# Last stage of a transformer kernel: GpSimd's variance chains one to two ticks later, the second feed-forward four ticks later

## The edit

The chains of GpSimd move from the front of its list for tick T to the end of the list for tick T + 1 (those of `NORM_AT`) or T + 2 (the centred ones); the first two stay at their ticks. The users of the `NORM_AT` chains (`turn_rows`, `high_rows`, `centre_rows`, `low_rows`, and `add_bias` on GpSimd) move one tick later, and the first `NORM_AT` entry one tick earlier. The second feed-forward enters two double ticks, so four ticks, later, and the pipeline has four ticks more.

```diff
-    SECOND = {p: 2 * p + 15 for p in range(NP2)}
+    SECOND = {p: 2 * p + 17 for p in range(NP2)}
...
-    NORM_AT = {(10 if w == 0 else 8 + 8 * w): w for w in range(NW)}
+    NORM_AT = {(9 if w == 0 else 8 + 8 * w): w for w in range(NW)}
...
             @block.tensor
...
-                    if T - 1 in NORM_AT:
-                        turn_rows(NORM_AT[T - 1])
+                    if T - 2 in NORM_AT:
+                        turn_rows(NORM_AT[T - 2])
...
             @block.scalar
...
-                    if T - 1 in NORM_AT:
-                        high_rows(NORM_AT[T - 1])
+                    if T - 2 in NORM_AT:
+                        high_rows(NORM_AT[T - 2])
...
             @block.vector
...
-                    if T - 1 in NORM_AT:
-                        centre_rows(NORM_AT[T - 1])
-                        low_rows(NORM_AT[T - 1])
+                    if T - 2 in NORM_AT:
+                        centre_rows(NORM_AT[T - 2])
+                        low_rows(NORM_AT[T - 2])
...
             @block.gpsimd
...
                     some = n in PAIR or n - 2 in PAIR
-                    for k, chain in enumerate(CHAINS):
-                        if chain[0] == T:
-                            inverse_root(k)
                     if T == 2:
...
                         expand(i - L_TURN + 1)
                     if some and not even:
                         scale_back(n)
-                    if T - 1 in NORM_AT:
-                        add_bias(NORM_AT[T - 1])
+                    if T - 3 in NORM_AT:
+                        add_bias(NORM_AT[T - 3])
+                    for k, chain in enumerate(CHAINS):
+                        if T == chain[0] + (0 if k < 2 else 1 + chain[3]):
+                            inverse_root(k)
```

## The computation

```python
x = x + 0.5 * L0_ffn(layernorm(x))         # routed experts
x = x + L0_attn(layernorm(x))              # causal, over the sequence
x = x + 0.5 * L0_ffn(layernorm(x))
x = x + 0.5 * L1_ffn(layernorm(x))         # the last stage of the kernel: these
x = x + L1_attn(layernorm(x))              # three lines; this attention mixes the
x = x + 0.5 * L1_ffn(layernorm(x))         # 4 sequences at each position, 16 heads of 64

def L1_ffn(x):                             # fp4 = blocks of 16 along the last axis,
    h = silu(fp4(x) @ fp4(w_gate).T) * (fp4(x) @ fp4(w_up).T)   # scaled by their maximum,
    return fp4(h) @ fp4(w_down).T          # rounded to the grid 0, .5, 1, 1.5, 2, 3, 4, 6

def layernorm(x):
    return (x - mean(x)) / sqrt(var(x) + 1e-5)
```

## Baseline

| | |
|---|---|
| time, median of 3 runs | 2032.9 us (2028.83 to 2039.56) |
| the profiled execution's own time | 2027.84 us |
| its span in the profile | 2025.9 us |
| TensorE matmul, busy | 1604.6 us (79%) |
| VectorE, busy | 1249.7 us (62%) |
| ScalarE, busy | 1019.7 us (50%) |
| GpSimd, busy | 694.3 us (34%) |
| mean granted TensorE clock | 0.898 |
| last stage, from its first chain to the end | 1207 us to 2026 us of the span |

### One profiled run, no edit

One profiled execution on the slowest core, in us unless ns is written; L12 is line 12 of the kernel. 1 busy time (PEld: TensorE's weight loads), 2 busy tenths in 40 slices (PEclk: granted clock), 3 DMA queues, 4 the chain that ended last, 5 costly groups with the idle time before them and its releaser, 6 DMA issues. The chain is left out here.

```text
span 2025.9 us, 35225 instructions
## 1 busy us (share of the span) xinstructions
PE 1604.6 (79%) x12167; PEld 1108.3 (55%) x12167; DVE 1249.7 (62%) x2566; ACT 1019.7 (50%) x2035; POOL 694.3 (34%) x1144
## 2 busy tenths in 40 slices
PE   6998947999999999987988936766676766777664
PEld 5666735454555555546666823544565655555543
DVE  6634568887888787827535556765566664654433
ACT  2433422888888888853333412234454543544541
POOL 0786533111111111110886634223333334333331
PEclk9998978999999999996999976787788888988886
DMA  6122321111111111104122420000000000000000
GB/s 230 39 77 81 115 77 26 27 37 27 34 31 32 32 33 30 24 12 187 52 78 75 119 103 0 1 1 1 2 4 4 4 4 4 7 5 7 4 6 8
DMA packets 50493, 83.07 MB, mean 41 GB/s; under 512 B 11124, under 2 KB 35124, under 8 KB 49652
## 3 DMA queue, kind: packets, MB, share of 16 engines
q1 hardware_dynamic: 41236, 62.07, 10.6%
q0 software_dynamic: 9088, 18.76, 2.7%
HBM read 43.18 MB, written 31.22 MB: 37 GB/s over the span
## 5 line engine op out<-in xcount | busy, mean ns | idle before, releaser
L1883 DVE TENSOR_REDUCE z_parts<-z_pM 128x4 f32<-128x512 f32 x576 | 373.2, 686 | 97.1 <-PE z_pM L1621 93.2
L1798 ACT ACTIVATE z_Pr<-z_pE 128x512 f32<-128x512 f32 x576 | 322.5, 597 | 86.7 <-PE z_pE L1645 83.9
L1645 PE MATMUL z_pE<-z_QM,z_QK 128*128 128x512 f32 x576 | 250.5, 437 | 9.9 <-DMA z_QM<-z_Q 7.4
L1990 POOL TENSOR_SCALAR_AFFINE_SELECT z_Pr<-z_Pr 128x512 f32<-128x512 f32 x128 | 81.6, 637 | 482.4 <-ACT z_Pr L1798 482.4
L1621 PE MATMUL z_pM<-z_KM,z_Q 128*128 128x512 f32 x576 | 233.4, 410 | 1.5 <-DVE z_Q L1873 0.9
L1645 PEld LDWEIGHTS z_pE<-z_QM,z_QK 128*128 128x128 f32 x576 | 107.6, 187 | 160.7 <-ACT z_Pr L1798 92.3
L356 POOL DMA_INDIRECT slot_results<-m_yq,m_xq x156 | 154.3, 989 | 99.8 <-ACT m_yq L561 67.7
L1020 PE MATMUL f_p<-k_ident,f_pm 128*128 128x128 f32 x256 | 48.2, 320 | 146.2 <-POOL f_pm L1407 136.9
L332 POOL DMA_INDIRECT slot_rows<-m_XN,m_dest x128 | 130.6, 1020 | 94.5 <-DVE m_dest L650 59.1
L1658 PE MATMUL z_pO<-z_Pr,z_V 128*9 128x512 f32 (+3 forms) x1536 | 159.3, 488 | 0.1
L960 PE MATMUL f_gup<-s_wguT,f_xT 128*128 128x352 f32 x256 | 115.9, 539 | 23.9 <-DVE f_src L1240 12.8
(11 more groups left out here) (274 smaller groups left out, 3953.8 us busy)
## 6 DMA issues: line engine op xcount, KB each, us to landing
slot_rows<-in_c_pad SPq DMA_DIRECT2D x2, 5070.0 KB, 23.6
m_xq<-slot_rows SPq DMA_DIRECT2D x38, 260.0 KB
z_QM<-z_Q SPq DMA_DIRECT2D x128, 64.0 KB, 2.0
z_KM<-z_QK SPq DMA_DIRECT2D x60, 128.0 KB, 2.4
m_raw<-in_gu SPq DMA_DIRECT2D x2, 2048.0 KB, 8.8
m_XN<-slot_results SPq DMA_DIRECT2D x8, 512.0 KB
m_raw<-slot_results SPq DMA_DIRECT2D x8, 512.0 KB, 5.7
slot_results<-m_yq,m_xq POOLq DMA_INDIRECT x156
```

Of the source, the lines that this page charges most:

```text
L1645: mm(pE[e % 2][:, :].rearrange("p (h c) -> p h c", h=4), QK[G % RING][:, kt * P:(kt + 1) * P], QM[half][:, :, q * P:(q + 1) * P], start=Tr ...
L1798: a.activation(Pr[j % 4][:, :, q * P:(q + 1) * P], pE[e % 2][:, :].rearrange("p (h c) -> p h c", h=4), ACT.Exp, scale=DH0 ** -0.5).then_in ...
L1883: v.tensor_reduce(parts[:, qt, kb, :], pM[n % 3][:, :].rearrange("p (h k) -> p h k", h=4), AX.X, ALU.max).then_inc(maxed, 1)
L1990: g_.affine_select(blk, blk, [[0, 4], [1, P]], ALU.is_ge, 0.0, base=0, channel_multiplier=-1).then_inc(selected, 1)
```

## Timing with the edit

Change in run time: -5.2%.

| | before | after |
|---|---|---|
| time, median | 2031.05 us (10 runs, 2028.47 to 2039.56) | 1925.09 us (9 runs, 1921.91 to 1934.07) |
| ratio, 95% interval | | 0.9481 (0.9461 to 0.9501) |
| profiled execution: time, span | 2027.84, 2025.9 us | 1925.56, 1923.6 us |
| mean granted TensorE clock | 0.898 | 0.917 |

What follows compares the result with a forecast made beforehand. In the last stage TensorE was taken to be paced by GpSimd. 99 us less idle minus 15 us of longer end gave 84 us, about 88 with the centring: 1945 us, 8 times in 10 between 1910 and 1985.

Steps and rivals of the forecast that it cites:

- the right cause: Last stage: TensorE's transposes idle 136.9 us because the expansion stands behind GpSimd's variance chain, which needs VectorE's last work.
- the place and the lateness: Chain behind the expansion and one or two ticks later, so neither GpSimd nor the expansion waits for VectorE's tail.
- 99 of the 137 us: Idle time of TensorE's transposes: at most 18 x 7.6 = 137 us removed, counted as 18 x 5.5 = 99 us.
- The score masks and ScalarE's copies: Other waits expected to come up behind the removed transpose waits; the reason for counting 99 us, not 137 us.
- The longer end: Four added feed-forward ticks at the end: 20.0 us per pair, less a covered last chain of about 5 us, plus 15 us.
- row centring: VectorE's row centring: a few us saved, taking the sum from 84 to about 88 us.
- the 5.8 us: In a tick with a chain, 5.8 of 12.8 us lie between the end of VectorE's last statistic and the transposes.
- The feared way to lose: Chain at an even tick's end holds up the next expansion as before, nothing saved, longer end paid: 2053 us; slower 0.05.

## Afterwards

### Why the prediction was right: the queue behind the wait, and where its sizes were off

**The main cause.** GpSimd works through its list in order. Before, the chain at its front waited for VectorE's last statistics of the tick, and the expansion of the attention weights, which needs nothing of them, stood behind it. TensorE's transposes waited 136.9 us for it, in 18 waits; after the change 0.5 us. With the chains moved behind the expansion and nothing else changed the kernel took 1929.0 us beside 2037.59 us before (ratio 0.9469), with 0.6 us of these waits; with the whole change the ratio is 0.9481. So the prediction named the right cause, and this one move alone gives as much as the whole change.

**Which half of the change did it.** The prediction took the place and the lateness as one thing. They are two cures for the same wait: with the chains later but at the front of the list again, the ratio was 0.9468, with the same 0.5 us of waits, though GpSimd still sat 110.5 us in front of its chains. The second feed-forward's four ticks gain nothing by themselves: added alone they made the kernel slower, 1.0066 (1.0048 to 1.0084).

**How much of the waits is kept.** The prediction counted 99 of the 137 us, since other waits would come up. From the first to the last weight transpose TensorE's idle time fell by 98.2 us. The waits that came up in this stretch, the kernel after (engine and operation, whom it waited for: us, times, longest):

```profile
PE f_tf L952 <- POOL f_q L1383: 18.1, 5, 6.8
PE f_gup L960 <- DVE f_src L1240: 17.5, 11, 2.9
PE f_p L935 <- DVE f_kb L1252: 16.1, 9, 3.7
```

In the same stretch the kernel before had 6.4 us at the first, none at the second and 6.8 us at the third, so together they grew by 38.5 us. That matches what was not kept: 136.4 us of waits for the expansion went, but only 98.2 us of idle time, a difference of 38.2 us. The size was right, but the reason was not. The score masks and ScalarE's copies had been named; TensorE's waits for ScalarE's copies (f_qb) grew by only 1.3 us, from 9.4 to 10.7. What came up is VectorE's product of the feed-forward (f_src), the scaling of the quantised rows on GpSimd (f_q), for which TensorE's turn of them (L952) waits, and VectorE's f_kb. That 99 came so near to 98.2 is therefore in part luck.

**What was left out: the clock.** TensorE's busy time in that stretch fell by 20.2 us, from 425.2 to 405.0, at a granted clock of 0.95 where it was 0.87. Against the kernel with only the four ticks added, which does the same work in it, the fall is 17.5 us (422.5 to 405.0, at 0.86 and 0.95); the other 2.7 us are work that the four ticks moved to the end. In the kernel before, the stretch ahead of one wait, and the one from the transposes that ended it (length, busy us of PE, PEld, DVE, ACT, POOL, granted clock, DMA), and from TensorE's timeline the transposes in each (start us, duration us, and in brackets the idle time before):

```profile
1851.00:1856.00 5.00, 5.00 (x82) 4.10 (x84) 1.56 (x5) 2.40 (x6) 0.00 (x0) 1.00 0.01 3
1864.00:1868.00 4.00, 3.87 (x17) 3.81 (x18) 0.15 (x1) 0.60 (x1) 1.09 (x2) 0.50 0.00 0
...
1851.20 0.60 PE L1020 MATMUL f_p<-k_ident,f_pm 128*128 128x128 f32 x4
1864.13 1.11 PE L1020 MATMUL f_p<-k_ident,f_pm 128*128 128x128 f32 x4 [5.30 <-POOL f_pm L1407]
```

TensorE had sat idle for 5.3 us before 1864.13, and then worked at half its full clock, the lower of its two levels: the four transposes took 1.11 us where four of them took 0.60 us at 1851.20 and full clock. So a wait cost more than its own length. The Trainium skill tells of this in "TensorE: Matmul & The Clock Gate", section "HAM oscillation — how this bites in real kernels": in a matmul kernel that waits for a DMA after each tile, TensorE is throttled in the wait and the next tile starts at the slow clock. This trace agrees, 0.50 behind the idle time against 1.00 ahead of it, though the wait here is for GpSimd.

**The longer end.** The prediction put it at plus 15 us, a round of 20 us less a last chain of 5 us that it held to be covered; it was 23.3 us (60.2 to 83.5). The four ticks alone gave 17.6 us (77.8). The other 5.7 us are the chain again, which is not covered: in two of the last rounds it stands ahead of the scaling f_q and holds it up, so that f_q comes 9.4 us after the quantisation's start instead of 6.4 us. It does so because it is stretched: in the last round it took 7.6 us (1866.07 to 1873.64), beside VectorE's quantisation, where one of the kernel before took 4.5 us. At 4.5 us it would have been done by 1870.6, which is when f_q would have come without a chain (an estimate, 6.4 us after 1864.23). With the chains as late but at the front of the list the end took 78.0 us, and with the centred chains one tick later instead of two 77.3 us.

**The sum.** Expected were 99 us less idle, some 4 us of row centring, and 15 us of longer end: 88 us. The spans show 98.2 us less idle time, 20.2 us less work in the stretch with transposes (17.5 us of it by the faster matmuls), 6.2 us ahead of the first transpose, 1.0 us ahead of the stage, and 23.3 us of longer end: 102.3 us. The row centring shows ahead of the first transpose, where TensorE's wait for the centred rows fell from 15.8 to 3.9 us. Two terms were mis-sized, and in opposite ways: the clock, at nothing in the sum, gave 17.5 us, and the end cost 8.3 us more than was counted. So the sum came out nearer than its terms. One reading was off but is no term of the sum: the 5.8 us given from the end of VectorE's last statistic to the transposes run from its start (1858.30); from its end it is 5.65 us.

**The feared way to lose.** The prediction said that the chain at the end of an even tick might hold up the next expansion as much as before. It did not, at 0.5 us. But the same mechanism works on f_q: chains made twelve operations (3.4 us) longer cost the changed kernel 69.2 us in this stage, with L952's waits for f_q up from 90.3 to 131.5 us. With the chains one tick earlier than in the change, at a tick whose next list has no f_q in the second half of the stage, the kernel took 1912.32 us, ratio 0.9411 (0.9395 to 0.9426), a clear step below the change. Since the chain is also shorter there (4.5 us instead of 7.5 to 7.7 us for the last six), that step does not tell the place from the length. At that tick chains made longer by the same twelve operations still cost 47.8 us, so GpSimd's list has other tight places, of which 21.4 us of waits for the expansion were seen and the rest not resolved.

### What to carry to other kernels

On an engine that works in order, look at what stands behind an instruction that waits, not only at what waits for its result: moving the patient work behind the urgent work took 108.6 us off this kernel (2037.59 to 1929.0) with no schedule made longer. When a wait of TensorE is taken away, look at the granted clock behind each wait as well, since the work that follows gets shorter too. After such a move find out what now stands behind the moved work; here it was the scaling of the quantised rows. Find out as well what now runs beside it: here it was VectorE's quantisation, which stretched the chain from 4.5 to 7.6 us. Moving the centred chains by one tick, away from both, made 0.7% of the time (0.9481 to 0.9411).

### What the runs showed of the hardware

GpSimd's small operations of the chain took about 0.2 us in most places and 1.12 us in some. The timeline of the kernel after shows when (start us, duration us, engine, operation):

```profile
1844.13 1.16 DVE L1225 SCALAR_TENSOR_TENSOR f_y<-f_src,f_rs 128x960 f32<-128x960 f32 x1
...
1844.25 1.12 POOL L1359 TENSOR_SCALAR f_root<-f_root 128x2 f32<-128x2 f32 x1
...
1845.41 0.65 DVE L1227 TENSOR_SCALAR f_m<-f_y 128x960 uint32<-128x960 uint32 x1
1845.45 0.66 POOL L1361 TENSOR_TENSOR f_sq<-f_root 128x2 f32<-128x2 f32 x1
...
1846.09 1.16 DVE L1229 SCALAR_TENSOR_TENSOR f_y<-f_m,f_y 128x960 f32<-128x960 f32 x1
1846.19 1.12 POOL L1362 TENSOR_TENSOR f_sq<-f_sq,f_var 128x2 f32<-128x2 f32 x1
...
1847.29 1.16 DVE L1231 SCALAR_TENSOR_TENSOR f_y<-f_m,f_y 128x960 f32<-128x960 f32 x1
1847.39 1.13 POOL L1363 TENSOR_SCALAR f_sq<-f_sq 128x2 f32<-128x2 f32 x1
1848.61 0.19 POOL L1364 TENSOR_TENSOR f_root<-f_sq,f_root 128x2 f32<-128x2 f32 x1
```

Each of the three at 1.12 us starts about 0.1 us behind an operation of VectorE with two inputs in SBUF and ends about 0.07 us behind its end; the one at 0.66 us lies in the same way beside VectorE's f_m, which reads one tile. A chain that falls among the quantisation's steps so took 7.7 us (1843.95 to 1851.63), where the kernel before took 4.5 us for one at the end of the stage. The changed kernel puts its last six chains there, since the end of an even tick's list lies behind `negate` (L1375), which waits for the quantisation's first steps. With the chains at the front of the same list, or one tick earlier, the last six took 4.5 us each. The Trainium skill has this in "SBUF — State Buffer", section "Who interferes with whom": a VectorE instruction with two SBUF inputs contends with a GpSimd instruction that reads SBUF, and the port pair that they share is an exclusive lock. These rows agree, 1.12 us against 0.20 us.
